# Three quantised layers of a resident decoder: key, value and weight-rounding work placed elsewhere, hidden tiles in three pieces, norms handed over by tile

## The chip, the cores and the metric

The kernel runs on one core of a Trainium2 chip. Time is device microseconds of one execution; less is better. Engines run their own instruction streams and meet through semaphores: TensorE (PE, with PEld for its weight loads), VectorE (DVE), ScalarE (ACT), GpSimd (POOL) and the DMA queues fed by SyncE (SP). Matmul results land in eight PSUM banks, written `bank[b][i]` here (two batches b, four banks i each).

## The reference

The input x is (2, 512, 128) in float32, and stays in the core's memory through eight residual layers. Each adds to x a function of a layer norm of x; the changed parts of the kernel serve the first five:

```python
x = x + xcond0(_layernorm(x), ctx, ...)   # 16-head attention over 77 context rows
x = x + bit_ffn(_layernorm(x))            # binary layer: rounded activations, three-valued weights
x = x + align(ctx, _layernorm(x), ...)    # windowed alignment attention, tanh(cat @ W_c.T)
x = x + fp4_ffn(_layernorm(x))            # 4-bit layer: blocks of 16 on the E2M1 grid
x = x + xcond2(_layernorm(x), ctx, ...)   # attention again
x = x + moe(_layernorm(x))
x = x + xcond3(_layernorm(x), ctx, ...)
x = x + local_transformer(_layernorm(x))  # two layers of local attention and a gated FFN

def bit_ffn(x):   # act_quant: max |row| / 127, round; weight_quant: mean |w|, round, clip to -1..1
    h = silu(act_quant(x) @ wq_gate.T) * (act_quant(x) @ wq_up.T)
    return act_quant(h) @ wq_down.T
def fp4_ffn(x):   # q = grid value of x / (max |block| / 6), times the scale
    h = silu(q(x) @ q(w_gate).T) * (q(x) @ q(w_up).T)     # 352 hidden columns
    return q(h) @ q(w_down).T
```

## The kernel before, in words

The whole network is one launch, written by hand, engine by engine: `STAGES` lists eleven stages, and each engine's block walks through them in that order, calling that stage's function (`bit_pe`, `bit_act`, `bit_dve` for stage 1, and so on). There is no scheduler, so the order of the calls in these functions is the order of the instructions on that engine. Tokens are in four tiles of 128 rows (NT = 4) for each of two batches (B = 2).

The stages that matter here are 0 and 4 (`x_*`, attention), 1 (`bit_*`, the binary layer), 2 (`mono_*`, alignment) and 3 (`fp4_*`, the 4-bit layer). In the profiled execution stage 1 runs from 57.7 to 91.9 us, stage 2 from there to 106.3, stage 3 to 160.1.

- Norms: VectorE computes statistics, GpSimd the power (`ln_pool`, L392), VectorE the four normalised tiles of a batch (`ln_apply`, L375); `y_ready[b]` rises once after the fourth. `yT_pe` (L405) then turns the four tiles on TensorE and ScalarE copies them out as `yT`.
- Keys and values of the three attention layers do not depend on x. `keys_pe` (L429, L431) and `values_pe` (L440, L441) make them on TensorE, each as a product with the context and then a product with a single row (the bias, or delta), two products for each slot or part; `keys_act`, `values_act` (L450 to L463) copy them out and `keys_pool`, `values_pool` (L485, L496) mask them. Those of the second attention are made at the start of stage 1, those of the third at the start of stage 3.
- Binary layer: `turn_y`, then for each tile a gate and an up product (`gate_up`, L930, L931), silu on ScalarE (L981), product on VectorE (`hidden`, L886), then for a whole batch the maxima (`scales`, a reduction over 2048 columns, L865) and the rounding (ScalarE L987 for batch 0, VectorE L902 for batch 1), then transposes (L939), copies (L992) and the down product (L946). `scales(0)` stands on VectorE ahead of all four `hidden(1, t)`.
- The rounding of the 4-bit weights: GpSimd divides, ScalarE takes sizes (`fp4w_size`, L1175), VectorE rounds (`fp4w_round`, L1181, L1182), GpSimd scales back (`fp4w_back_pool`, L1194): three weights, all in stage 2.
- 4-bit layer: `fp4_scale` (L1234 to L1237), `fp4_size` (L1243, ScalarE), `fp4_round` (L1248 to L1251), `gate_up` (L1327, L1328), silu (L1384), product (`gate`, L1275); the 352 hidden columns are turned in four pieces of 88 (`transposes`, L1340), copied (L1390) and multiplied (`down`, L1351).
- `keep_busy` (L398) issues 128x512 products of constants whose result nobody reads.

Of the kernel before, what the change touches and what calls it, by code (L numbers as in the profile page):

```python
# [8 lines left out]
ALU = mybir.AluOpType  # L9
# [27 lines left out]
FP4_R = FP4_I // FP4_C  # L37
E_N, DFF = 8, 256
# [17 lines left out]
def build(nc, A, packed, out):  # L56
    ctx = ExitStack()
    with ctx:
# [138 lines left out]
        wdT = wdT_buf[0:FP4_R, :].rearrange("p (c d) -> p c d", c=FP4_C)  # L197
# [169 lines left out]
        def ln_apply(dve, k, b):  # L367
# [6 lines left out]
            for t in range(NT):  # L374
                ins = v.tensor_scalar(to[:, t, :], from_[:, t, :], mv[b][:, t, 0:1], rstd[b][:, t:t + 1],  # L375
                                      ALU.subtract, ALU.mult)
            ins.then_inc(y_ready[b], 1)
# [22 lines left out]

        def yT_pe(pe, k, b, src, ready, value):
# [13 lines left out]
        KV_BANK = ((bank[0][0], bank[1][0]), (bank[0][1], bank[1][1]), (bank[0][0], bank[1][0]))  # L415
        V_BANK = ((bank[0][2], bank[0][3]), KV_BANK[1], KV_BANK[2])
        KV_V = (SLOTS * KEYS, SLOTS * KEYS + P)

        def keys_pe(pe, i):

            for b in range(B):
                if i == 1:
                    pe.wait_ge(x_done[b], 1)
                if i == 2:
                    pe.wait_ge(act_out[b], 2)
                kv = KV_BANK[i][b]
                for s in range(SLOTS):
                    dst = kv[:, s * KEYS:(s + 1) * KEYS]
                    te.matmul(dst, W["a_wk"][:, i, s * SROWS:(s + 1) * SROWS], W["a_ctx"][:, b, 0:KEYS],  # L429
                              start=True, stop=False)  # L430
                    ins = te.matmul(dst, W["a_unit"][0:1, 0:SROWS], W["a_delta"][0:1, b, :], start=False, stop=True)  # L431
                ins.then_inc(k_psum[b], 1)

        def values_pe(pe, i):

            for b in range(B):
                kv = V_BANK[i][b]
                for c0, c1, at, n in ((0, P, KV_V[0], P), (P, GK0, KV_V[1], V0)):
                    dst = kv[0:c1 - c0, at:at + n]
                    te.matmul(dst, W["a_ctx"][:, b, c0:c1], W["a_wv"][:, i, 0:n], start=True, stop=False)  # L440
                    ins = te.matmul(dst, ones_row[0:1, 0:c1 - c0], W["a_rows"][0:1, i, 0:n], start=False, stop=True)  # L441
                ins.then_inc(kv_psum[b], 1)

        def keys_act(act, i):
            for b in range(B):
                act.wait_ge(kv_psum[b], i + 1) if i else act.wait_ge(k_psum[b], i + 1)
# [86 lines left out]
        def x_pe(pe, k):  # L533
# [102 lines left out]
            yT_pe(pe, k, 0, Y[0], y_ready[0], LN_AT.index(k) + 1)  # L636
# [4 lines left out]
            yT_pe(pe, k, 1, Y[1], y_ready[1], LN_AT.index(k) + 1)  # L641
# [53 lines left out]
            if k + 1 in YT_AT:  # L695
                keep_busy(bank[0][0][:, :], 2)
                yT_pe(pe, k + 1, 0, (X if k == 6 else Y)[0], y_ready[0], LN_AT.index(k + 1) + 1)
# [6 lines left out]
        def x_act(act, k):  # L704
# [164 lines left out]
        def y_round(dve, b):  # L869

            dve.wait_ge(y_ready[b], LN_AT.index(1) + 1)
# [8 lines left out]
        def bit_dve(dve, k):  # L880
# [15 lines left out]
            for b in range(B):  # L896
                for t in range(NT):
                    hidden(b, t)
                scales(b)
# [13 lines left out]
        def bit_pe(pe, k):  # L913
# [7 lines left out]
            def gate_up(b, t):  # L921
                if t == 0:
                    pe.wait_ge(kv_sb[b], 2)
# [26 lines left out]

            keys_pe(pe, 1)
            words_pe(pe)
            values_pe(pe, 1)
# [4 lines left out]
            turn_y(1)  # L958
            for b in range(B):
                for t in range(2 - 2 * b, NT):  # L960
                    gate_up(b, t)
            for b in range(B):
                if b:
                    keep_busy(bank[0][0][:, :], 3)
# [6 lines left out]
        def bit_act(act, k):  # L971
# [23 lines left out]
            words_act(act)  # L995
            keys_act(act, 1)
# [1279 lines left out]
```

## Time and profile before

| | us |
|---|---|
| median of 3 runs (610.56 to 613.72) | 610.69 |
| the profiled execution | 610.68 |
| its span, first to last instruction | 608.9 |
| mean granted clock of TensorE, as a share | 0.952 |

The page gives busy time by engine, and the span in 40 slices. A timeline row is start, duration, engine, line, operation, output and inputs, the count of merged instructions, and in square brackets the idle time before it with what ended it. A float32 product shows as two instructions. PEclk is the granted TensorE clock as a share of 2.4 GHz: 0.5 is 1.2 GHz. A few matmul records are missing from the trace (the first L930 among them).

### The profile page before, as it was taken

The numbers are of one execution on the slowest core, as the hardware profiler recorded it, in microseconds if no ns is written. First come the engines' busy times: TensorE is split into PE (matmuls) and PEld (weight loads), VectorE is DVE, ScalarE is ACT, GpSimd is POOL, SyncE is SP. The second block draws the span as 40 slices with busy tenths as digits, with TensorE's granted clock in tenths as the row PEclk, the third lists the DMA queues.
The fourth block names the chain that finished last, engine by engine and source line by source line (L and its number), as shares of the span: only waits on it lengthen the run. The fifth ranks groups of instructions, "written<-read, shape, count | busy, mean of one in ns | idle before, by whom it ended". The sixth has DMA issues, their size and how long they took to land. (4 is left out here: it accounts for less than half of the span.)

```text
span 608.9 us, 9755 instructions
## 1 busy us (share of the span) xinstructions
PE 533.6 (88%) x3857; PEld 348.6 (57%) x3858; DVE 387.9 (64%) x891; ACT 261.4 (43%) x571; POOL 131.6 (22%) x153
## 2 busy tenths in 40 slices
PE   5899687877889899999989889989889889978897
PEld 3546355545663546666654546667764466667754
DVE  5787868778485765545776779924453499544452
ACT  2164564424246232222136365456653445366641
POOL 4731202300100100000131157830010177500010
PEclk9999769677899899999999999989999999989999
DMA  8400000000000000000150000500000000500000
GB/s 297 188 2 1 1 2 0 1 0 0 2 1 2 0 1 1 1 1 0 42 213 1 0 1 0 120 5 2 2 2 0 1 1 8 117 1 3 2 1 36
DMA packets 6088, 16.09 MB, mean 26 GB/s; under 512 B 2144, under 2 KB 3177, under 8 KB 5274
## 3 DMA queue, kind: packets, MB, share of 16 engines
q1 hardware_dynamic: 6042, 15.46, 8.0%
q8 instruction: 31, 0.51, 0.4%
q14 instruction: 15, 0.12, 0.1%
HBM read 11.20 MB, written 0.52 MB: 19 GB/s over the span
## 5 line engine op out<-in xcount | busy, mean ns | idle before, releaser
L392 POOL TENSOR_TENSOR rstd<-veps,neg_half 128x4 f32<-128x4 f32 x20 | 20.8, 1041 | 359.7 <-DVE veps L357 359.7
L1596 POOL TENSOR_TENSOR rotAbuf<-qnbuf,wdT_buf 128x512 f32<-128x512 f32 x32 | 47.7, 1512 | 41.4 <-issue 29.6
L1630 PE MATMUL bank<-late_buf,yT 128*128 128x512 f32 x96 | 44.7, 600 | 7.4 <-ACT yT L1766 4.4
L1484 ACT ACTIVATE big<-bank,w_mb 128x512 f32<-128x512 f32 x32 | 22.0, 687 | 59.5 <-PE bank L1424 59.5
L1544 DVE SCALAR_TENSOR_TENSOR big<-bank,w_mb,big 128x512 f32<-128x512 f32 x32 | 24.0, 750 | 33.0 <-ACT big L1484 33.0
L1833 ACT ACTIVATE prT<-bank,mx 128x128 f32<-128x128 f32 x128 | 34.5, 394 | 11.6 <-DVE mx L1920 11.6
L1904 DVE TENSOR_TENSOR rotBbuf<-qnbuf,wtmp 128x512 f32<-128x512 f32 x32 | 39.2, 1265 | 0.1
L1920 DVE TENSOR_REDUCE mx<-bank 128x4 f32<-128x512 f32 x32 | 20.6, 686 | 27.8 <-PE bank L1692 27.8
L750 DVE TENSOR_REDUCE qnbuf<-bank 128x8 f32<-128x616 f32 (+1 forms) x36 | 35.4, 1012 | 3.0 <-PE bank L550 2.1
L1461 PEld LDWEIGHTS bank<-late_buf,big 128*128 128x128 f32 x256 | 30.6, 192 | 6.6 <-issue 6.5
L1424 PE MATMUL bank<-yT,late_buf 128*128 128x512 f32 x64 | 33.6, 607 | 0.0
L1423 PE MATMUL bank<-yT,late_buf 128*128 128x512 f32 x64 | 33.2, 600 | 0.0
L1630 PEld LDWEIGHTS bank<-late_buf,yT 128*128 128x128 f32 x96 | 16.8, 189 | 25.7 <-issue 13.5
L1461 PE MATMUL bank<-late_buf,big 128*128 128x128 f32 x256 | 31.0, 276 | 0.5 <-ACT qbuf L1492 0.5
L590 PE MATMUL bank<-qbuf,Kg 32*128 32x512 f32 (+2 forms) x144 | 30.6, 623 | 0.1
L550 PEld LDWEIGHTS bank<-Kg,qbuf 32*128 32x128 f32 x384 | 22.9, 184 | 7.9 <-DVE qnbuf L750 3.3
L550 PE MATMUL bank<-Kg,qbuf 32*128 32x77 f32 (+1 forms) x384 | 26.8, 324 | 0.2
L1814 ACT ACTIVATE qbuf<-bank 128x512 f32<-128x512 f32 x16 | 9.6, 597 | 39.3 <-PE bank L1658 39.3
L1737 PE MATMUL bank<-big,sS 128*64 128x65 f32 x512 | 21.6, 238 | 5.3 <-ACT sS L1842 5.3
L1654 PEld LDWEIGHTS bank<-w_keys,rotAbuf 128*128 128x128 f32 x128 | 15.8, 191 | 16.2 <-POOL rotAbuf L1596 13.0
L1877 DVE TENSOR_REDUCE ss<-prT 128x16 f32<-128x1024 f32 x16 | 19.4, 1211 | 8.5 <-ACT prT L1775 8.5
L398 PE MATMUL bank<-w_keys,ones_sq 128*128 128x512 f32 x52 | 24.5, 606 | 0.0
(303 smaller groups left out, 1181.3 us busy)
## 6 DMA issues: line engine op xcount, KB each, us to landing
late_buf<-in_mL SPq DMA_DIRECT2D x3, 1024.0 KB
big<-big SPq DMA_DIRECT2D x4, 520.0 KB, 5.7
big<-big SPq DMA_DIRECT2D x4, 390.0 KB, 3.8
late_buf<-in_lLqkv SPq DMA_DIRECT2D x1, 1536.0 KB, 6.6
w_keys<-in_keys SPq DMA_DIRECT2D x1, 979.5 KB
w_query<-in_query SPq DMA_DIRECT2D x1, 768.0 KB, 7.0
late_buf<-in_lLw SPq DMA_DIRECT2D x1, 682.0 KB, 8.6
X<-in_x SPq DMA_DIRECT2D x2, 256.0 KB, 5.2
```

Of the source, the lines that this page charges most:

```text
L398: te.matmul(dst, ones_sq[:, :], ident[:, :].rearrange("p (a c) -> p a c", a=1).to_broadcast([P, 4, P]), start=True, stop=True)
L550: ins = te.matmul(to[g][:, c0:c1], qT[b][rows, s, t * P:(t + 1) * P], Kg[i][b][rows, c0:c1], start=True, stop=True)
L590: te.matmul(bank[0][n % RING][0:c1 - c0, :], Kg[i][b][rows, c0:c1], qT[b][rows, s, :], start=True, stop=True).then_inc(s_psum[b], 1)
L750: v.tensor_reduce(Mx[b][:, t, groups[0]:groups[-1] + 1, R_MAX:R_MAX + GS], banks[t % 2 if b == 0 else 1][:, groups[0]:groups[-1] + 1, 0:GK ...
L1423: te.matmul(bank[b][0][:, :], W["mL1"][:, e, f * P:(f + 1) * P], yT[b][:, :], start=True, stop=True)
L1424: te.matmul(bank[b][1][:, :], W["mL2"][:, e, f * P:(f + 1) * P], yT[b][:, :], start=True, stop=True)\
L1461: ins = te.matmul(bank[b][2][:, t * P:(t + 1) * P], big[b][:, at:at + P], W["mL3"][:, e, f, :], start=(f == 0), stop=(f == EC - 1))
L1544: v.scalar_tensor_tensor(out=big[b][:, at:at + S], in0=bank[b][1][:, :], scalar=W["mb2"][:, e, f:f + 1], in1=big2[b][:, (2 + c % 2) * S:(3 ...
L1596: gp.tensor_tensor(rotA[b][:, a, :, :], qn[b][:, a, :, :], tabC[:, t, a:a + 1, :].to_broadcast([P, LH, LD]), ALU.mult)\
L1630: ins = te.matmul(bank[b][j][:, :], yT[b][:, t * P:(t + 1) * P], W["lLqkv"][:, l, j * LHD:(j + 1) * LHD], start=True, stop=True)
L1833: ins = sc.activation(Pn[b][f][:, c * P:(c + 1) * P], bank[b][f][:, c * P:(c + 1) * P], ACT.Exp, bias=mx[b][:, at:at + 1])
L1904: ins = v.tensor_tensor(rotB[b][:, :, :, h * H2:(h + 1) * H2], qn[b][:, :, :, (1 - h) * H2:(2 - h) * H2], tabS[:, t, :, h * H2:(h + 1) * H ...
```

## The change

1. `keys_pe` and `values_pe`: the single-row product comes first and once, over both slots or parts (154 or 224 columns), so that there are three products where four stood.
2. The second attention's values go from stage 1 to stage 2 on TensorE, ScalarE and GpSimd; its keys stay in stage 1 behind `words_pe`, and GpSimd masks them in stage 2. The third attention's keys and values stay on TensorE in stage 3 but use other banks; ScalarE copies them behind two silus instead of at the stage's start, and GpSimd masks them behind the norm of stage 4.
3. Rounding of the first 4-bit weight goes on VectorE into stage 1, the sizes of all three on ScalarE to stage 1's start.
4. Binary layer: six of eight `hidden` tiles come ahead of `scales(0)`; the gate-and-up order and `keep_busy` places change (five there, none of the three ahead of batch 1's transposes).
5. 4-bit layer: pieces of 128, 128 and 96 columns; the order of down products and transposes of batch 1 changes; one `keep_busy`.
6. `y_ready[b]` rises after each normalised tile, and `turn_normed` turns each tile as it comes.

```diff
-            ins.then_inc(y_ready[b], 1)
+                v.tensor_scalar(to[:, t, :], from_[:, t, :], mv[b][:, t, 0:1], rstd[b][:, t:t + 1],
+                                ALU.subtract, ALU.mult).then_inc(y_ready[b], 1)
...
+        def turn_normed(pe, k, b, src):
+            for t in range(NT):
+                pe.wait_ge(y_ready[b], normed(k, t))
+                ins = te.transpose(bank[b][3][:, t * P:(t + 1) * P], src[:, t, :], ident[:, :])
+            ins.then_inc(yT_psum[b], 1)
...
                 if i == 2:
-                    pe.wait_ge(act_out[b], 2)
+                    pe.wait_ge(act_out[1], 2 + 2 * b)
...
+                    if i == 1 and n == 7:
+                        act.wait_ge(kblk_ready[b], NX)
+                        act.wait_ge(vblk_ready[b], NX)
...
             for b in range(B):
-                if b:
-                    keep_busy(bank[0][0][:, :], 3)
...
         def mono_dve(dve, k):
-            for j in range(2):
-                fp4w_round(dve, j)
+            fp4w_round(dve, 1)
...
-            keep_busy(bank[0][1][:, :], 2)
+            values_pe(pe, 1)
+            keep_busy(bank[0][1][:, :], 1)
...
         def fp4_act(act, k):
-            keys_act(act, 2)
-            values_act(act, 2)
...
+            for half in range(2):
+                down(0, half)
+            for half in range(2):
+                transposes(1, half)
+                down(1, half)
...
                 if k == 1:
+                    fp4w_back_pool(pool, 0)
+                if k == 2:
                     keys_pool(pool, 1)
+                    fp4w_back_pool(pool, 1)
                     values_pool(pool, 1)
+                    fp4w_back_pool(pool, 2)
+                if k == 4:
+                    keys_pool(pool, 2)
+                    values_pool(pool, 2)
```

TensorE at the start of stage 1, from the last product of stage 0 to the first transposes of Y; before:

```order
L628 MATMUL bank<-w_query,qbuf 128x128 x6
L429 MATMUL bank<-w_keys 128x77
L431 MATMUL bank<-w_lines 128x77
...
L1063 MATMUL bank<-monobuf,w_c_wa 128x77
L1064 MATMUL bank<-w_c_wc,w_keys 77x128
L440 MATMUL bank<-w_keys 128x128
L441 MATMUL bank<-w_lines,ones_row 128x128
...
L918 MATMUL bank<-w_keys,big 128x128 x4
```

and now:

```order
L1093 MATMUL bank<-w_c_wc,w_keys 77x128
L438 MATMUL bank<-w_lines 128x154
L441 MATMUL bank<-w_keys 128x77 x2
L438 MATMUL bank<-w_lines 128x154
L441 MATMUL bank<-w_keys 128x77 x2
L399 MATMUL bank<-w_keys,ones_sq 128x512 x2
L942 MATMUL bank<-w_keys,big 128x128 x4
```

Twenty products stood ahead of the transposes (L918, now L942); twelve stand there now, two of them the constant ones of `keep_busy`, and the words (L1063, L1064) come first.

VectorE in stage 1, from the scales of Y to the rounding of batch 1; before:

```order
L877 TENSOR_SCALAR deq<-aclip,wmean 128x4 x2
L886 SCALAR_TENSOR_TENSOR big<-bank,deq,big 128x512 x4
L865 TENSOR_REDUCE amax<-big 128x4
...
L886 SCALAR_TENSOR_TENSOR big<-bank,deq,big 128x512 x4
L865 TENSOR_REDUCE amax<-big 128x4
...
L902 TENSOR_SCALAR big<-big,qs 128x512 x4
```

and now:

```order
L894 TENSOR_SCALAR deq<-aclip,wmean 128x4 x2
L903 SCALAR_TENSOR_TENSOR big<-bank,deq,big 128x512 x2
L1209 SCALAR_TENSOR_TENSOR f4w<-big,f4w 88x512
L1210 SCALAR_TENSOR_TENSOR f4w<-big,f4w 88x512
L903 SCALAR_TENSOR_TENSOR big<-bank,deq,big 128x512 x4
L882 TENSOR_REDUCE amax<-big 128x4
...
L903 SCALAR_TENSOR_TENSOR big<-bank,deq,big 128x512 x2
L882 TENSOR_REDUCE amax<-big 128x4
...
L926 TENSOR_SCALAR big<-big,qs 128x512 x4
```

Two tiles of batch 1 moved ahead of the first reduction, and a weight's two rounding steps (L1209, L1210) moved in.

ScalarE at the start of stage 3; before:

```order
L1145 ACTIVATE table<-zeros 128x1
L450 ACTIVATE rotAbuf<-bank,kbias_0,kscale 128x77
L451 ACTIVATE Kg_0<-bank,kbias_0,kscale 128x77
...
L463 ACTIVATE Vc_1<-bank 77x4x8
L1243 ACTIVATE big<-big 128x512
```

and now:

```order
L1173 ACTIVATE table<-zeros 128x1
L1270 ACTIVATE big<-big 128x512
...
L1410 ACTIVATE big<-bank 128x352
L1270 ACTIVATE big<-big 128x512
L1410 ACTIVATE big<-bank 128x352
L463 ACTIVATE rotAbuf<-bank,kbias_0,kscale 128x77
```

The ten copies of keys and values stood ahead of the first size (L1243, now L1270) and stand behind the second silu (L1410) now.

## Rows read from the trace of the kernel before

**Rows 1.** The page: busy time, share of the span and count by engine

```profile
PE 533.6 (88%) x3857; PEld 348.6 (57%) x3858; DVE 387.9 (64%) x891; ACT 261.4 (43%) x571; POOL 131.6 (22%) x153
```

**Rows 2.** Stretches by granted clock: busy us and count by engine, then PEclk

```profile
65.24:72.06 6.82, 4.94 (x14) 2.24 (x16) 4.18 (x9) 4.79 (x13) 1.78 (x5) 0.50 0.00 0
...
75.48:85.72 10.24, 8.22 (x38) 5.51 (x39) 8.15 (x17) 8.16 (x12) 0.00 (x0) 0.50 0.00 0
...
109.61:130.09 20.48, 16.49 (x49) 10.71 (x48) 15.19 (x37) 6.61 (x19) 4.95 (x8) 0.50 0.00 1
...
153.98:157.40 3.42, 3.42 (x18) 3.33 (x17) 1.09 (x8) 1.18 (x2) 1.01 (x1) 0.50 0.03 7
```

**Rows 3.** TensorE in order of time: start, us, instruction, idle before

```profile
57.74 0.34 PE L429 MATMUL bank<-w_keys 128*128 128x77 f32 x2
...
60.63 0.45 PE L1063 MATMUL bank<-monobuf,w_c_wa 128*128 128x77 f32 x2
...
84.69 3.31 PE L398 MATMUL bank<-w_keys,ones_sq 128*128 128x512 f32 x6
87.84 1.04 PE L939 MATMUL bank<-w_keys,big 128*128 128x128 f32 x8
...
97.40 2.03 PE L1108 MATMUL bank<-monobuf,yT 128*128 128x77 f32 x16
...
153.80 1.80 PE L1340 MATMUL bank<-w_keys,big 128*88 128x128 f32 x8 [4.94 <-DVE big L1251]
155.39 4.70 PE L1351 MATMUL bank<-wdT_buf,qbuf 88*128 88x128 f32 x32
```

**Rows 4.** VectorE in order of time, binary layer

```profile
61.83 0.87 DVE L874 TENSOR_SCALAR big<-Y,qs 128x128 f32<-128x128 f32 x4
...
65.17 1.50 DVE L874 TENSOR_SCALAR big<-Y,qs 128x128 f32<-128x128 f32 x4
...
68.63 1.48 DVE L886 SCALAR_TENSOR_TENSOR big<-bank,deq,big 128x512 f32<-128x512 f32 x2 [1.44 <-ACT big L981]
...
72.88 2.29 DVE L865 TENSOR_REDUCE amax<-big 128x4 f32<-128x2048 f32 x1
...
79.47 0.75 DVE L886 SCALAR_TENSOR_TENSOR big<-bank,deq,big 128x512 f32<-128x512 f32 x1 [0.53 <-ACT big L981]
...
91.94 1.13 DVE L907 SCALAR_TENSOR_TENSOR X<-bank,deq,X 128x128 f32<-128x128 f32 x4 [4.35 <-PE bank L946]
```

**Rows 5.** GpSimd in order of time, masks of keys and values beside it

```profile
65.39 0.57 POOL L485 TENSOR_TENSOR Kg<-rotAbuf,w_keys 128x231 f32<-128x231 f32 x1 [0.95 <-ACT Kg L451]
65.92 0.34 POOL L496 TENSOR_TENSOR Va<-rotAbuf,w_keys 128x96 f32<-128x96 f32 x1
```

**Rows 6.** ScalarE in order of time, binary layer

```profile
75.62 0.81 ACT L987 ACTIVATE big<-big,up_round,qs 128x512 f32<-128x512 f32 x1 [2.07 <-DVE qs L867]
77.48 0.69 ACT L981 ACTIVATE big<-bank,deq 128x512 f32<-128x512 f32 x1 [1.05 <-PE bank L931]
```

**Rows 7.** VectorE in order of time, alignment layer

```profile
98.80 1.43 DVE L1182 SCALAR_TENSOR_TENSOR f4w<-big,f4w 88x512 f32<-88x512 f32 x1
100.16 0.85 DVE L1080 TENSOR_REDUCE mx<-bank 128x4 f32<-128x308 f32 x2
```

**Rows 8.** VectorE in order of time, 4-bit layer

```profile
116.28 0.95 DVE L1248 SCALAR_TENSOR_TENSOR big<-big 128x512 f32<-128x512 f32 x1 [1.76 <-ACT big L1243]
...
130.61 0.53 DVE L1275 TENSOR_TENSOR big<-bank,big 128x352 f32<-128x352 f32 x1 [1.15 <-ACT big L1384]
...
152.85 0.89 DVE L1251 TENSOR_TENSOR big<-big,sS 128x704 f32<-128x704 f32 x1
...
160.12 0.69 DVE L1283 TENSOR_TENSOR X<-X,bank 128x512 f32<-128x512 f32 x1 [4.99 <-PE bank L1351]
```

**Rows 9.** TensorE in order of time, the last stage's norm

```profile
586.90 0.66 PE L405 MATMUL bank<-w_keys,Y 128*128 128x128 f32 x4 [0.58 <-DVE Y L375]
587.40 10.46 PE L1972 MATMUL bank<-yT,late_buf 128*128 128x512 f32 x24
```

More of the change, by code:

```diff
@@ L895, in bit_dve @@
             y_round(dve, 1)
[L896 to L899, printed above, removed]
+            hidden(0, 0)
+            hidden(0, 1)
+            fp4w_round(dve, 0)
+            hidden(0, 2)
+            hidden(0, 3)
+            hidden(1, 0)
+            hidden(1, 1)
+            scales(0)
+            hidden(1, 2)
+            hidden(1, 3)
+            scales(1)
             dve.wait_ge(scaled[1], 1)
@@ L958, in bit_pe @@
             turn_y(1)
-            for b in range(B):
-                for t in range(2 - 2 * b, NT):
-                    gate_up(b, t)
-            for b in range(B):
-                if b:
-                    keep_busy(bank[0][0][:, :], 3)
+            gate_up(0, 2)
+            gate_up(0, 3)
+            gate_up(1, 0)
+            gate_up(1, 1)
+            pe.wait_ge(h_sb[0], 3)
+            keep_busy(bank[0][0][:, :], 1)
+            gate_up(1, 2)
+            gate_up(1, 3)
+            keep_busy(bank[0][0][:, :], 2)
+            for b in range(B):
                 for t in range(NT):
@@ L995, in bit_act @@
             words_act(act)
+            for j in range(3):
+                fp4w_size(act, j)
             keys_act(act, 1)
-            values_act(act, 1)
             turned_y(0)
@@ L1128, in mono_act @@
         def mono_act(act, k):
-            for j in range(3):
-                fp4w_size(act, j)
             for b in range(B):
                 yT_act(act, k, b)
+            values_act(act, 1)
             for b in range(B):
@@ L1312, in fp4_pe @@
             values_pe(pe, 2)
+            for b in range(B):
+                pe.wait_ge(kv_sb[b], 2)
             fp4w_pe(pe)
@@ L1322, in gate_up @@
                     pe.wait_ge(w4T_sb, 1)
-                    pe.wait_ge(kv_sb[b], NX)
+                    if b:
+                        for other in range(B):
+                            pe.wait_ge(kv_sb[other], NX)
                 if t >= 2:
@@ L1348, in down @@
                     pe.wait_ge(hqT_sb[b], HQ + t + 1)
[L1349 removed]
+                    for c, hc in enumerate(FP4_CH):
                         at = t * 512 + c * P
[L1351 to L1352 removed]
+                        ins = te.matmul(bank[b][2][:, t * P:(t + 1) * P], qbuf[b][0:hc, at:at + P], wdT[0:hc, c, :],
+                                        start=(c == 0), stop=hc != P)
                 if half:
@@ L1367, in fp4_pe @@
             gate_up(1, 3)
-            for b in range(B):
-                if b:
-                    transposes(1, 0)
-                    transposes(1, 1)
-                for half in range(2):
-                    down(b, half)
+            for half in range(2):
[3 more added lines that the diff above has]
+                down(1, half)
         def fp4_act(act, k):
-            keys_act(act, 2)
-            values_act(act, 2)
             def turned_y(b):
```

94 lines of the change are left out of this document (46 added, 48 removed).

## Prediction, made before the changed kernel ran

> **What bounds the kernel now.** I read the page first, then the stretches by granted clock, then the engines one by one from 57.7 us (the end of stage 0) to 160.1 us. TensorE is busy for 88% of the span and VectorE for 64% [rows 1], but in the three changed stages neither is simply full: the end is set by a chain that changes engine many times, and TensorE runs a large part of it at the lower clock. Of the four stretches shown, 41 us in all, every one is at 0.50, so 1.2 GHz; in the longest, 109.61 to 130.09, VectorE has 15.2 of 20.5 us busy and TensorE 16.5 [rows 2]. The reader should see three kinds of loss: TensorE work of no urgency ahead of urgent work (eight key products from 57.74 to 60.63, 0.36 us each [rows 3]), engines that wait for an engine that does something else (brackets in [rows 8]: 1.76 and 1.15 us), and a tail in which VectorE waits 4.99 us for TensorE [rows 8].
>
> I walk the changed order with durations from rows and compare each milestone with the same one before. The profiled execution took 610.68 us around a span of 608.9, so it stands at the median (610.69) and no correction is needed.
>
> **Stage 0: 0.4 us.** Fewer single-row products save about 1.3 us of TensorE at the very start, but the norm of x is what is waited for; what counts is that each tile is turned when it comes (see norms). I take 0.4.
>
> **Stage 1, first half.** Ahead of the transposes of Y stood 20 products, 16 of them at 0.36 [rows 3]; now there are 4 word products, 6 key products and 2 constant ones, and ScalarE's value copies are gone. TensorE would be ready 1.4 us earlier; but now VectorE decides. GpSimd's masks [rows 5] no longer lie beside its rounding of Y, which took 1.50 us beside them and 0.87 alone [rows 4], so it is free at about 66.4 and its first hidden tile starts there and not at 68.63 [rows 4]. Then six hidden tiles at 0.74 (1.48 for two [rows 4]) and one weight's rounding at 1.4 [rows 7] take 5.8 us: the reduction for batch 0 starts at 72.2, not 72.88. From the scales (2.7 us later), ScalarE is the limit: it alternates rounding (about 0.72 start to start) and silu (0.62) [rows 6], so the last hidden tile comes at 77.6, against 79.47 [rows 4]: 1.9 us earlier, of which about 1.7 arrive at batch 0's last down product.
>
> **Stage 1, batch 1.** Before, three constant products ran from 84.69 to 87.84 [rows 3] ahead of the transposes, although batch 1 had been rounded by then: 3.15 us, now gone. Their work was the clock: in 75.48 to 85.72 it is 0.50 [rows 2], and batch 1 ran at full clock after them. Now its first half runs at 1.2 GHz: four transposes take 0.9 us instead of 0.5, which costs 1.2 us over the batch. Stage 1: 1.7 + 3.15 - 1.2 = 3.6. Bounds: full clock throughout 4.8; half clock to its end 2.6. I take the middle: before, the full clock came back while three constant products and nothing else ran, and batch 1's chain has few gaps.
>
> **Stage 2: 1.3 us.** VectorE reached the row maxima at 100.16 only because it was rounding two weights (second steps end there [rows 7]), while the score products had started at 97.40 [rows 3]. One rounding, 1.4 us, is gone. What is late next is TensorE: the values (6 products, 2.2 us) now stand ahead of the transposes, where they fill the wait for the norm (91.9 to 95.6) but leave it about 0.4 us late, which the tile-wise transposes give back. GpSimd's masks fall on VectorE's norm tiles here. Price: four VectorE tiles went from 0.87 to 1.50 beside two to five masks [rows 4, 5], so I take 0.4 off and add 0.3 for the last turned tile. Bounds 0.5 to 2.
>
> **Stage 3: 6.0 us.** (a) ScalarE copied keys and values first, and VectorE waited 1.76 us for its first size; the rounding behind it took 0.95 beside GpSimd, against about 0.70 alone [rows 8]. Both go: 2.0. TensorE's transposes wait for just this rounding, so the gate products follow it. (b) The 1.15 us before 130.61 is a wait for a silu [rows 8] whose product now comes ahead of batch 1's transposes; the moved copies (2.2 us on ScalarE) fit while VectorE rounds: 1.15, all or nothing. (c) From there to the last rounding, ended at 153.74 [rows 8], VectorE is nearly full, so three pieces for four (6 transposes per pair of tiles, not 8) are worth nothing there. (d) In the tail they are: 153.74 to 160.12 [rows 8] holds eight transposes (1.6), a copy, and 16 products as 32 instructions (4.5 us) [rows 3]. Now half of the down products come earlier, and of the rest three transposes, one copy, three more, one copy and 6 products are left, twelve instructions: 0.6 + 0.5 + 0.5 + 1.4 at full clock, 1.1 more at half. 6.4 becomes 3.0 to 4.2; I take 3.6, so 2.8. Sum 2.0 + 1.15 + 2.8 = 6.0.
>
> **Norms by tile, stages 4 to 10: 2.1 us.** The four transposes start 0.06 us after the last tile and the next product starts 0.50 after them [rows 9]. With three turned already, about 0.15 is left: 0.35 each, at six entries (stages 4, 5, 6, 7, 8, 10). An increment on each of the four tiles is free in the best case; the hidden tiles, which have one each, keep 0.74 [rows 4], so I take 0. Were it 0.05 on each of 80 tiles it would be 4 us less the slack, which is why the range leans up.
>
> **Third attention's masks behind stage 4's norm: -0.5.** Six GpSimd operations, two of 0.57 and four of 0.34 [rows 5], 2.5 us, now lie beside the four norm tiles of batch 1 in stage 4. Bounds: nothing, to 2.5 if VectorE stood still for all of them; by the nearest row, 0.63 for four tiles [rows 4], I take 0.5. ScalarE's new wait for these masks comes at its eighth exponential, about 15 us later, and holds nothing.
>
> The Trainium skill speaks against these moves: "SBUF — State Buffer", Who interferes with whom, says that when GpSimd and a VectorE operation of a two-port mode want the shared pair, the second fully blocks until the first is done. The rows show a slowdown of 0.63 for four tiles, not a wait for the whole group; by the rule taken over all the masks, the two norms would lose 2 us more each and the time would be 602.
>
> **Sum.** 0.4 + 3.6 + 1.3 + 6.0 + 2.1 - 0.5 = 12.9 us: 610.7 - 12.9 = **597.8**.
>
> **The rivals.**
> - *Forecast* (594.5 to 601): chance 0.54.
> - *The clock stays low* from 75.5 us into stage 2: the constant products that used to stand before batch 1, with which it came back, are gone. For: every changed stretch already fell to 0.50 after gaps [rows 2]. Against: batch 1's chain is nearly gapless. Seen scores, values and a constant product take 4.3 us at full clock and some 7.5 at half; the slack in front of them is 3.9. With 1.0 more in batch 1: 601 to 603.5. Chance 0.16.
> - *Masks block norms*: each of two norms waits for the whole mask group, 2.5 us less the 0.5 taken, 4 us in all: 602. Chance 0.06.
> - *A better clock*: the lower-clock stretch ahead of 72.06 [rows 2] goes because the constant products keep it up, and those that come after stage 4 fall elsewhere or away; 3.4 us at half clock cost 1.7 where TensorE bounds. Two or three of these: 591 to 594.5. Chance 0.15.
> - *Hidden anyway*: the moved work was off the chain, only removed waits of 3 to 5 us stay: 605 to 610. Chance 0.05.
> - *Slower*: the new gap in stage 3. TensorE has its weights turned at about 106.5 but waits for rounded Y until 111, then works in short bursts. If it stays at 1.2 GHz from there through the attention of stage 4 (which needs about 43 us, TensorE mostly full), TensorE-bound work loses half of its time: 16 us of such work would undo the gain of 12.9 and 3 more, so it decides once the low clock lasts about 32 us past 157.4. That gives 614 to 620. Against: before, a gap of 4.94 us [rows 3] cost one stretch of 3.42 us [rows 2]. Chance 0.04.
>
> **How the numbers follow.** The likeliest case gives 597.8. Below 592 I leave 0.08, above 603.5 0.12 (half hidden, slower, blocked masks in part): the range is 592 to 603.5. A measurement tells about 0.5% (3 us) from no change. Faster by more than that (under 607.6): forecast, low clock, masks, better clock and part of hidden, 0.93 of the cases as listed; since a walk through five engines leaves out what it does not see, I say 0.91. Same 0.05, slower 0.04.
>
> **What would show it.** Stage 1's end (the add of batch 1, 91.94 before [rows 4]) at about 88; the first maxima of stage 2 at about 95; no wait ahead of the first rounding in stage 3, the second layer's silu wait gone; the last add of stage 3 (160.12) at about 148.5; each transposes-to-product interval at a norm shorter by 0.35. The prediction is wrong if ScalarE, which got the sizes of all three weights ahead of its key copies, holds up the first gate product; if VectorE's reduction of batch 0, now behind one weight and two tiles more, starts after 73; or if granted clock stays at 0.50 between 86 and 100.

## The result, and the profile after

The changed kernel takes **598.33 us** (median of 4 runs, 596.82 to 599.76) where the kernel before, timed beside it, takes 612.21. The ratio, estimated over the runs, is 0.9748 (the two medians alone give 0.977), 95% interval 0.970 to 0.9795, so 2.0 to 3.0% faster. The profiled execution took 598.61 us around a span of 596.8; of the span 12.1 us went (608.9 before). The prediction was 597.8. Ratios leave out executions more than 1.5% above the fastest of their kernel; medians do not. Lines moved by a few numbers: the norm (L375) is L377, its transposes (L405) L409, fillers (L398) L399.

The page after, busy time by engine, as [rows 1]:

```profile
PE 524.8 (88%) x3812; PEld 339.1 (57%) x3813; DVE 386.7 (65%) x891; ACT 260.0 (44%) x571; POOL 130.4 (22%) x153
```

Stretches of the changed kernel by granted clock (busy us and count of each engine, PEclk at the end), as [rows 2]:

```profile
63.35:66.76 3.41, 3.41 (x7) 1.39 (x6) 3.27 (x14) 0.93 (x4) 0.18 (x1) 0.50 0.00 0
...
80.41:87.24 6.83, 5.41 (x33) 4.55 (x33) 6.43 (x16) 5.84 (x9) 0.00 (x0) 0.50 0.00 1
87.24:107.70 20.46, 19.34 (x134) 15.04 (x134) 15.25 (x56) 9.79 (x25) 7.54 (x11) 1.00 0.00 1
107.72:117.96 10.24, 5.54 (x20) 3.72 (x19) 8.23 (x25) 2.38 (x6) 1.38 (x1) 0.50 0.00 0
...
145.27:148.68 3.41, 3.41 (x18) 3.35 (x17) 3.27 (x12) 0.26 (x2) 0.00 (x0) 0.50 0.00 0
```

TensorE is busy for 9 us less; what shrank more is time at 0.50. The four low stretches shown hold 24 us where the four of [rows 2] held 41 (all of them in stages 1 to 3: 31 after, 48 before), and all of stage 2 ran at full clock. TensorE of the changed kernel in order of time (start, us, instruction, idle before), as [rows 3]:

```profile
63.06 3.42 PE L399 MATMUL bank<-w_keys,ones_sq 128*128 128x512 f32 x4
66.27 0.85 PE L942 MATMUL bank<-w_keys,big 128*128 128x128 f32 x4
...
94.19 0.72 PE L409 MATMUL bank<-w_keys,Y 128*128 128x128 f32 x5
95.12 0.84 PE L409 MATMUL bank<-w_keys,Y 128*128 128x128 f32 x3 [0.20 <-DVE Y L377]
95.80 2.03 PE L1137 MATMUL bank<-monobuf,yT 128*128 128x77 f32 x16
...
113.34 1.12 PE L416 MATMUL bank<-w_keys,big 128*128 128x128 f32 x4 [4.01 <-DVE big L1278]
...
147.57 1.37 PE L1367 MATMUL bank<-w_keys,big 128*128 128x128 f32 x6
149.00 1.60 PE L1378 MATMUL bank<-wdT_buf,qbuf 128*128 128x128 f32 x12
```

A filler is a product of constants that `keep_busy` issues. The two new ones at 63.06 (four instructions) ran at half clock, and the transposes of rounded Y stood behind them. VectorE in order of time, as [rows 4, 7, 8]:

```profile
69.47 1.41 DVE L903 SCALAR_TENSOR_TENSOR big<-bank,deq,big 128x512 f32<-128x512 f32 x2 [1.51 <-ACT big L1009]
...
74.75 2.27 DVE L882 TENSOR_REDUCE amax<-big 128x4 f32<-128x2048 f32 x1
...
80.18 0.75 DVE L903 SCALAR_TENSOR_TENSOR big<-bank,deq,big 128x512 f32<-128x512 f32 x1 [0.53 <-ACT big L1009]
...
90.14 1.13 DVE L931 SCALAR_TENSOR_TENSOR X<-bank,deq,X 128x128 f32<-128x128 f32 x4 [1.85 <-PE bank L970]
...
92.70 2.87 DVE L377 TENSOR_SCALAR Y<-X,mv,rstd 128x128 f32<-128x128 f32 x8
...
96.86 0.48 DVE L1108 TENSOR_REDUCE mx<-bank 128x4 f32<-128x308 f32 x1
...
111.15 0.68 DVE L1275 SCALAR_TENSOR_TENSOR big<-big 128x512 f32<-128x512 f32 x1
...
123.94 0.52 DVE L1298 TENSOR_TENSOR big<-bank,big 128x352 f32<-128x352 f32 x1
...
146.43 0.89 DVE L1278 TENSOR_TENSOR big<-big,sS 128x704 f32<-128x704 f32 x1
...
150.64 0.69 DVE L1306 TENSOR_TENSOR X<-X,bank 128x512 f32<-128x512 f32 x1 [1.92 <-PE bank L1378]
...
152.76 2.99 DVE L377 TENSOR_SCALAR Y<-X,mv,rstd 128x128 f32<-128x128 f32 x8
```

The wait ahead of the first rounding (111.15, before 1.76) and the one ahead of the second gate product (123.94, before 1.15) are gone; the wait for the last add is 1.92 where it was 4.99.

**Stage by stage.** Each stage is measured from the start of its first norm instruction to that of the next stage, so a stage contains its own norm. "Low" is time at granted clock 0.50 in stages 1 to 3. Times of runs are medians; the ratio is to the kernel before, timed beside each.

| kernel | stage 0 ends | 1 | 2 | 3 | low, 1 to 3 | 4 | 5 | span | median us | ratio (95%) |
|---|---|---|---|---|---|---|---|---|---|---|
| before | 58.67 | 35.83 | 15.45 | 52.30 | 48 | 42.07 | 98.37 | 608.9 | 612.21 | |
| changed | 60.31 | 32.39 | 13.97 | 46.09 | 31 | 42.40 | 96.66 | 596.8 | 598.33 | 0.9748 (0.970-0.980) |
| e1 pairs | 60.21 | 34.09 | 20.27 | 46.86 | 51 | 43.81 | 96.65 | 606.0 | 606.01 | 0.9894 (0.984-0.995) |
| e2 whole norms | 58.15 | 31.50 | 16.62 | 46.96 | 41 | 44.12 | 98.53 | 603.5 | 604.26 | 0.9851 (0.980-0.990) |
| e3 masks early | 59.49 | 32.34 | 13.96 | 46.35 | 34 | 41.76 | 96.66 | 598.1 | 599.34 | 0.9758 (0.970-0.981) |
| e4 filler first | 56.91 | 31.56 | 16.60 | 47.00 | 41 | 42.40 | 96.65 | 596.4 | 598.81 | 0.9758 (0.971-0.981) |
| e5 no filler | 57.73 | 30.93 | 16.61 | 46.97 | 45 | 42.39 | 96.66 | 596.6 | 598.60 | 0.9740 (0.970-0.978) |
| e6 weight late | 58.80 | 31.92 | 15.53 | 46.94 | 38 | 42.39 | 96.66 | 597.5 | 600.51 | 0.9765 (0.972-0.981) |
| e7 tail order | 57.42 | 32.19 | 15.02 | 48.02 | 41 | 42.39 | 96.66 | 596.4 | 600.82 | 0.9782 (0.973-0.983) |
| e8 four pieces | 57.90 | 32.20 | 15.02 | 47.42 | 38 | 43.78 | 96.67 | 599.8 | 602.00 | 0.9799 (0.975-0.985) |
| e9 copies first | 58.20 | 30.45 | 15.04 | 46.88 | 35 | 43.81 | 96.67 | 595.2 | 598.32 | 0.9742 (0.969-0.979) |
| e10 before + tiles | 57.69 | 36.91 | 16.30 | 56.74 | 58 | 42.04 | 96.66 | 613.2 | 608.84 | 0.9899 (0.984-0.996) |
| e11 before + row first | 58.66 | 33.26 | 15.47 | 49.00 | 34 | 42.07 | 98.68 | 606.0 | 609.52 | 0.9927 (0.989-0.996) |
| e12 seven moves | 55.67 | 29.82 | 16.10 | 45.60 | 17 | 41.90 | 96.67 | 592.5 | 600.14 | 0.9771 (0.971-0.983) |

Between the two kernels the later stages differ by +0.33 (stage 6), -1.03 (7), +1.57 (8 and 9) and +0.36 us (10) of gain. With -1.64, 3.44, 1.48, 6.21, -0.33 and 1.71 for stages 0 to 5 this is the 12.1 us.

A single profile is one draw: stages 1 and 2 have the same code in the changed kernel, e3, e4, e7, e8 and e9, and together take 45.5 to 48.2 us there, by where the low stretches fall. So whole times carry the verdicts on a microsecond or two, and stage lengths are compared where their low time is alike. The changed kernel's own profile is a lucky draw in two stages: its stage 2 (13.97 with no low clock, 13.96 in e3) took 15.02 to 16.61 in e4, e5, e7, e8 and e9, and its stage 3 (46.09 with 20.5 us of low clock) took 46.94 to 47.00 in e4, e5 and e6 with 27 us of it, though the code of these stages is the same.

### The profile page after: what moved, and what is told of

The parts are those of the page before. It is cut to its first block and busy times, and to the rows that moved or that the text cites. A ratio compares the mean times of both kernels' runs of the same rounds, so it can differ in the third digit from the quotient of the medians.

```text
span 596.8 us, 9669 instructions
## 1 busy us (share of the span) xinstructions
PE 524.8 (88%) x3812; PEld 339.1 (57%) x3813; DVE 386.7 (65%) x891; ACT 260.0 (44%) x571; POOL 130.4 (22%) x153
## 5 line engine op out<-in xcount | busy, mean ns | idle before, releaser
L399 PE MATMUL bank<-w_keys,ones_sq 128*128 128x512 f32 x56 | 27.7, 625 | 0.5 <-DVE big L903 0.5
```

What stands on the lines that cost most here:

```text
L399: te.matmul(dst, ones_sq[:, :], ident[:, :].rearrange("p (a c) -> p a c", a=1).to_broadcast([P, 4, P]), start=True, stop=True)
```

## Experiments

Eleven undo or add one part, in the changed kernel (e1 to e9) or in the one before (e10, e11), and one tries for a better kernel. I had two theories beside the prediction's sum: that the parts add up, or that much of the gain comes through TensorE's clock.

**e1: the constants of keys and values product by product again.**

```
 for s in range(SLOTS):
+    dst = kv[:, s * KEYS:(s + 1) * KEYS]
+    te.matmul(dst, W["a_wk"][:, i, s * SROWS:(s + 1) * SROWS], W["a_ctx"][:, b, 0:KEYS],
+              start=True, stop=False)
+    ins = te.matmul(dst, W["a_unit"][0:1, 0:SROWS], W["a_delta"][0:1, b, :], start=False, stop=True)
```

(and the values likewise, with the one product ahead of the loop gone).

> The changed kernel with the key and value products of all three attentions written as pairs again (a product and its constant, piece by piece). Theory A, the thinner start keeps TensorE slow for longer: with pairs TensorE works 5.2 us ahead of the first norm instead of 3.8, the four query products of batch 1 take 1.98 us in all again (3.78 in the changed kernel), and stage 0 ends at 57.7 to 58.2 instead of 59.38; against it stand 0.6 us more in stage 1 and 0.3 in stage 2, so the whole comes out 0.5 to 1 us below the changed kernel. Theory B, where the clock rises at the start is chance and not this code: stage 0 ends between 57.7 and 59.6 whatever the order, and the whole is 0.5 to 1 us above the changed kernel.

606.01 us: 7.7 above the changed kernel (6.7 and 7.2 above e3 and e4, timed beside it), and more than half of the whole gain. Neither theory gave that. Stage 0 did not come back to 57.7 either (60.21, and its batch 1 queries took 3.78 us), so theory A falls. Most of the loss in the profile is in stage 2 (20.27 us), which the changed kernel's profile ran at full clock; stages 1, 3 and 4 are 1.7, 0.8 and 1.4 us longer. TensorE there, in order of time, and the stretches around it:

```profile
97.62 2.08 PE L399 MATMUL bank<-w_keys,ones_sq 128*128 128x512 f32 x2
99.49 1.92 PE L409 MATMUL bank<-w_keys,Y 128*128 128x128 f32 x8
101.33 3.67 PE L1137 MATMUL bank<-monobuf,yT 128*128 128x77 f32 x16
```

```profile
87.20:91.63 4.43, 3.23 (x36) 2.48 (x33) 2.65 (x14) 3.68 (x6) 1.01 (x1) 1.00 0.02 6
91.63:97.62 5.99, 5.99 (x23) 3.94 (x21) 5.65 (x22) 0.00 (x0) 2.10 (x3) 0.66 0.00 0
97.62:109.00 11.38, 11.17 (x51) 9.50 (x50) 4.86 (x12) 4.47 (x18) 2.47 (x6) 0.58 0.00 0
```

The value products take 4.76 us instead of 2.12 (from 92.86 to 97.62, from 91.18 to 93.30 in the changed kernel). The clock falls within them, the filler takes 2.08 instead of 1.05, and the transposes start 5.2 us after the norm instead of 1.5. VectorE then waits 4.84 us for the scores. The fall is not the pairs' alone: in e4 and e5, with one product ahead, it also came within the value products (at 87.70 and 87.82), and stage 2 took 16.6 us with 6.4 of low clock. So in these profiles 2.6 of the 6.3 us come with a low stretch whatever the layout, and 3.7 more came with the pairs, where 13.4 us were low. The runs show what the layout is worth in all; how the 7.7 us divide between the three attentions, and between longer products and clock, was not tried.

**e2: TensorE waits for a batch's whole norm.**

```
-for t in range(NT):
-    pe.wait_ge(y_ready[b], normed(k, t))
+pe.wait_ge(y_ready[b], normed(k))
+for t in range(NT):
```

> The changed kernel where TensorE waits for a batch's whole norm before it turns the first tile. Theory: each entry to stages 4, 5, 6, 7, 8 and 10 is 0.35 us later, so from the last norm of stage 3 on the kernel is 2.1 us longer, and stages 0, 1 and 2 give another 0.3 to 0.9 together. Rival, the turned tiles wait for ScalarE's copy of the whole batch anyway: under 0.3 us in all.

604.26: 5.9 us above the changed kernel, twice the theory. On the chain it is what was expected: stage 6 is 42.52 against 42.21, stage 10 24.41 against 24.04. One more part is the clock in stage 5 (98.53 against 96.66, of which 0.35 is the chain). The remaining 2 us or so are not located: the low stretches of its stages 2 and 4 also occur in runs that turn by tile. The same place of stage 5 in the kernel before, in e2 and in the changed kernel:

```profile
208.60:212.00 3.40, 2.93 (x7) 1.22 (x5) 2.40 (x9) 0.43 (x1) 0.00 (x0) 0.50 0.00 0
```

```profile
201.60:205.10 3.50, 3.12 (x7) 1.23 (x5) 2.43 (x9) 0.34 (x1) 0.00 (x0) 0.53 0.00 0
```

```profile
199.20:202.60 3.40, 2.71 (x16) 1.88 (x15) 3.26 (x12) 1.29 (x3) 0.00 (x0) 1.00 0.00 0
```

In all three profiles with whole norms (before, e2, e11) the clock is at 0.50 there and stage 5 takes 98.4 to 98.7; in all eleven by tile it takes 96.65 to 96.67. That this stretch goes with the norms by tile is shown by e2 and e10, each in one direction; why so little idle time decides it is not shown.

**e3: the third attention's masks in stage 3.** (`if k == 3:` for `if k == 4:` ahead of the two mask calls on GpSimd.)

> The changed kernel with the masks of the third attention ahead of stage 4's norm again, in stage 3, where GpSimd is free. Theory: the eight norm instructions of stage 4 take 2.35 us instead of 2.99 and stage 4's queries start 0.6 us sooner, since nothing of GpSimd stands beside them; 0.6 us below the changed kernel. Rival: the masks now stand beside VectorE's rounding in stage 3 and take 0.5 us or more there, so nothing is left.

The norm of stage 4, VectorE in order of time, is as expected:

```profile
152.14 2.35 DVE L377 TENSOR_SCALAR Y<-X,mv,rstd 128x128 f32<-128x128 f32 x8
```

It was 2.99 with the masks beside it, and stage 4 is 41.76 instead of 42.40. Stage 3 is 0.26 longer, with 3.4 us more of low clock. The whole, 599.34, does not resolve this: 0.6 us is below what the runs can tell.

**e4: a filler behind the first keys.**

```
 keys_pe(pe, 0)
+pe.wait_ge(consts, 2)
+keep_busy(bank[0][1][:, :], 1)
```

> The changed kernel with one more product of 512 columns (two instructions) behind the first keys, in the 1.37 us in which TensorE waits for the first norm. Theory A (the thinner start keeps TensorE slow): full clock by the query products of batch 1 (1.98 us for four), stage 0 ends near 57.7 instead of 59.38, 1.6 us below the changed kernel. Theory B (chance): no systematic change of the whole, stage 0's end anywhere between 57.7 and 59.6.

The four query instructions of batch 1 in the changed kernel, in e3 (same code up to here) and in e4, TensorE in order of time:

```profile
18.19 3.78 PE L555 MATMUL bank<-yT,w_query 128*128 128x512 f32 x4 [0.47 <-ACT yT L422]
```

```profile
18.63 1.98 PE L555 MATMUL bank<-yT,w_query 128*128 128x512 f32 x4 [0.49 <-ACT yT L422]
```

```profile
12.88 1.96 PE L555 MATMUL bank<-yT,w_query 128*128 128x512 f32 x4 [0.73 <-issue]
...
15.98 1.96 PE L555 MATMUL bank<-yT,w_query 128*128 128x512 f32 x4 [0.43 <-ACT yT L422]
```

The late rise in the changed kernel's profile was chance: e3 has it earlier with the same code. But a filler seems to move it: in e4 even the first batch's queries run at full clock (1.96; 3.35 to 3.75 in the nine profiles without it), and stage 0 ends at 56.91, the earliest but one. The whole is unchanged (598.81), as theory B has it: stage 2 of this profile met a low stretch and took 16.60 us instead of 13.97.

**e5: no filler ahead of stage 1's transposes.** (One line less: `keep_busy(bank[0][0][:, :], 2)` behind `keys_pe(pe, 1)`.)

> The changed kernel without the two fillers (four instructions) between the second attention's keys and the first turned tiles of stage 1. Theory: they ran at half clock from 63.06 to 66.48, the rounding they stand ahead of had ended at 64.26, and VectorE then waited 1.51 us for the first silu; without them the turned tiles start at 64.3 and stage 1 ends 1.5 us earlier. Rival, the fillers hold the clock: without them the stretch after 66.8 runs at half clock, the first hidden tile comes no earlier than at 69.5 and stage 1 is as long or up to 2 us longer.

Stage 1 is 30.93 us, 1.5 shorter, and VectorE's wait for the first silu is 0.33 instead of 1.51. The whole stays at 598.60. VectorE at the two places, then TensorE in stage 2, each in order of time:

```profile
65.70 1.48 DVE L903 SCALAR_TENSOR_TENSOR big<-bank,deq,big 128x512 f32<-128x512 f32 x2 [0.33 <-ACT big L1008]
...
95.46 0.48 DVE L1107 TENSOR_REDUCE mx<-bank 128x4 f32<-128x308 f32 x1 [2.61 <-PE bank L1136]
```

```profile
90.45 1.97 PE L399 MATMUL bank<-w_keys,ones_sq 128*128 128x512 f32 x2
92.21 1.92 PE L409 MATMUL bank<-w_keys,Y 128*128 128x128 f32 x8
```

Gained in stage 1, given back in stage 2, where filler and transposes ran at 1.2 GHz. The same happened in e4, whose stage 1 kept the filler, so it is where the low stretch falls and not this filler that decides; whether the filler has any use is open.

**e6: the first weight's rounding in stage 2 again.**

```
 hidden(0, 1)
-fp4w_round(dve, 0)
 hidden(0, 2)
...
 def mono_dve(dve, k):
+    fp4w_round(dve, 0)
     fp4w_round(dve, 1)
```

> The changed kernel with the first weight's rounding (1.4 us of VectorE) in stage 2 again, behind the norm. Theory, that of the prediction: stage 1 gains at most 0.6 us (the third hidden tile may start at 71.55 instead of 72.11, when its silu is done), stage 2 loses 1.4, and the sum is 0.8 to 1.4 us longer. Rival: stage 2's maxima wait for TensorE's products at half clock anyway, and the whole is unchanged or 0.6 us shorter.

600.51 us, 1.9 above e5 on the same chip. Stage 2 took 15.53 us with hardly any low clock (0.4 us) where the changed kernel took 13.97 with none: 1.56 lost, and 0.47 gained in stage 1, 1.1 in sum. The theory holds in size, though not cleanly: with the order of GpSimd changed too, the norm ran without masks beside it (2.36 us, not 2.87) and the second weight's last step took 1.47 us instead of 0.69 beside GpSimd.

**e7 and e8: the tail of stage 3.** e7 puts both transposes of batch 1 ahead of its products; e8 goes back to four pieces.

```
 for half in range(2):
     transposes(1, half)
+for half in range(2):
     down(1, half)
```

```
-FP4_CH = (128, 128, 96)
+FP4_CH = (88, 88, 88, 88)
```

> The changed kernel with both transposes of batch 1 ahead of both its last products at the end of stage 3, as before. Theory: the first half's last products (12 instructions, 2.7 us at half clock, 1.6 at full) then come after the last rounding, stage 3 is 1.6 to 2.7 us longer. Rival: ScalarE's two copies of the second half (1.4 us) must be waited for anyway and the first half's products fit under them: 0.2 to 1.0 us.

> The changed kernel with the 352 columns of the 4-bit layer in four pieces of 88 again instead of 128, 128 and 96. Theory: behind the last rounding stand 2 transposes and 4 products more at 0.11 to 0.23 us each, stage 3 is 0.6 to 1.2 us longer, and nothing else moves. Rival: as the transposes of batch 1's second half are the only ones behind the last rounding and ScalarE's copies take most of the rest, 0.3 us or less.

From the last rounding to the last add the changed kernel's profile needs 3.32 us (147.32 to 150.64), but its low clock ended 1.4 us after the rounding. Where it ended 3.2 to 3.4 us after it, as in e4, e5, e6 and e9, the same tail needs 4.12 to 4.24. That is what e7 and e8, with a low clock of that length, have to be held against. VectorE in e5:

```profile
145.02 0.89 DVE L1277 TENSOR_TENSOR big<-big,sS 128x704 f32<-128x704 f32 x1
...
150.12 0.69 DVE L1305 TENSOR_TENSOR X<-X,bank 128x512 f32<-128x512 f32 x1 [2.80 <-PE bank L1377]
```

In e7, TensorE and then VectorE, each in order of time:

```profile
145.33 1.54 PE L1367 MATMUL bank<-w_keys,big 128*128 128x128 f32 x6 [5.69 <-DVE big L1278]
146.66 3.83 PE L1378 MATMUL bank<-wdT_buf,qbuf 128*128 128x128 f32 x24
```

```profile
144.38 0.89 DVE L1278 TENSOR_TENSOR big<-big,sS 128x704 f32<-128x704 f32 x1
...
150.53 0.69 DVE L1306 TENSOR_TENSOR X<-X,bank 128x512 f32<-128x512 f32 x1 [3.86 <-PE bank L1378]
```

That is 5.26 us from the rounding's end at 145.27: 1.9 more than in the changed kernel's profile, but 1.05 more than in e5 (4.21), and stage 3 too is 1.0 to 1.1 longer (48.02 against 46.94 to 47.00, with 27 us of low clock each). So the order is worth about 1 us, the upper end of the rival, and not the theory's 1.6 to 2.7. In e8, VectorE:

```profile
144.87 0.89 DVE L1278 TENSOR_TENSOR big<-big,sS 128x704 f32<-128x704 f32 x1
...
150.42 0.69 DVE L1306 TENSOR_TENSOR X<-X,bank 128x512 f32<-128x512 f32 x1 [3.26 <-PE bank L1378]
```

The rounding ends at 145.76 and the add starts at 150.42: 4.66 us, 0.45 more than in e5 (1.3 more than in the changed kernel's profile), between theory and rival. e8's whole is 3.4 above e5, so more than its tail; stages 4 and 6 each held one low stretch there (43.78 and 43.62 us), for which e8 gives no cause.

**e9: ScalarE's copies of the third attention first.** (The two calls `keys_act(act, 2)` and `values_act(act, 2)` back at the head of `fp4_act`.)

> The changed kernel with ScalarE's copies of the third attention's keys and values at the head of stage 3 again. Theory, that of the prediction (front 1.76 us of wait, and ScalarE too late for the gate product later): stage 3 is 1.8 to 3 us longer. Rival, read from the changed kernel's trace: ScalarE is idle there from 105.4 to 109.87 and TensorE has the last value product done at 107.5, so with the shorter products the copies (2.8 us) fit ahead of the first size: 0 to 0.5 us; then it was the products and the norm, and not ScalarE's order, that cleared the front.

598.32 us, and stage 3 is 46.88 (46.94 to 47.00 in e4, e5, e6, with the same 27 us of low clock). ScalarE in order of time, where the copies end as the first size is wanted:

```profile
107.12 0.22 ACT L476 ACTIVATE Vc<-bank 77x32 f32<-77x32 f32 x1
107.20 0.66 ACT L1270 ACTIVATE big<-big 128x512 f32<-128x512 f32 x1
```

The rival holds: with the shorter products ScalarE's order is worth nothing that shows. The other half is in e1, where the products are pairs again and the copies go second: VectorE in stage 3 has neither wait there.

```profile
119.04 0.68 DVE L1275 SCALAR_TENSOR_TENSOR big<-big 128x512 f32<-128x512 f32 x1
```

**e10 and e11: one part alone in the kernel before.** e10 has only the increments and waits by tile; e11 has only the constant as one product ahead.

> The kernel before with the norms handed over tile by tile and nothing else changed. Theory A, that of the prediction: 0.35 us at each of six entries, 2.1 us less than before (a ratio near 0.9966). Theory B, from the undoing of it in the changed kernel (5.9 us): the shorter idle time of TensorE ahead of each stage also saves stretches at half clock, the one at the start of stage 5 in the first place (98.4 us with it, 96.7 without); 4 to 6 us less than before.

> The kernel before with each batch's key and value constants as one product ahead instead of one per piece, nothing else changed. Theory, from the undoing of it in the changed kernel (7.7 us): eight products fewer of about 0.4 us at half clock stand ahead of stage 1's first turned tiles and as many ahead of stage 3's copies; 3 to 7 us less than before, most of it before the third stage's norm. Rival: pairs cost only where the value products stand directly ahead of stage 2's turned tiles, which they do in the changed order alone; 1.5 us or less.

e10 took 608.84 against 613.67, 4.8 us less by the medians (6.4 without its longest execution) and 2.6 to 9.8 by the interval: theory B, and 2.1 lies just outside. Its profiled execution was that longest one (613.2 of span, 58 us of low clock in stages 1 to 3), yet stage 5 takes 96.66. e11 took 609.52, 4.2 us less (interval 2.3 to 6.6); the edit takes four products from each group of sixteen, not the eight that stand above. VectorE in stage 3 of e11, in order of time:

```profile
111.86 0.68 DVE L1248 SCALAR_TENSOR_TENSOR big<-big 128x512 f32<-128x512 f32 x1
...
154.27 0.69 DVE L1283 TENSOR_TENSOR X<-X,bank 128x512 f32<-128x512 f32 x1 [4.84 <-PE bank L1351]
```

The wait of 1.76 us is gone though ScalarE still copies first, and so is the one of 1.15; the tail's 4.84 stays. Stage 3 is 3.3 us shorter by the products alone (7 us less of it at low clock), and stage 1 2.6.

**e12: seven moves for a better kernel.**

```
+keep_busy(bank[0][1][:, :], 1)        # behind the first keys (e4)
+if k == 3: keys_pool(2), values_pool(2)   # masks (e3)
-keep_busy(bank[0][0][:, :], 2)        # ahead of stage 1's transposes
+keep_busy(bank[0][0][:, :], 1)
+keep_busy(bank[0][3][:, :], 1)        # between transposes in stage 1, one more ahead
-values_pe(pe, 1)                      # ahead of stage 2's transposes
+values_pe(pe, 1)                      # behind stage 2
+keep_busy(bank[0][0][:, :], 1)        # three times in stage 3
+copies(1, 0)                          # ahead of fp4_size(1, 2)
```

> The changed kernel with seven small moves: a filler behind the first keys, the third attention's masks in stage 3, one filler instead of two ahead of stage 1's turned tiles and two more in TensorE's idle time at the end of stage 1, the second attention's values behind stage 2 instead of ahead of its turned tiles, three fillers in stage 3's idle times, and ScalarE's first two copies of batch 1 ahead of its last size. Theory: stage 0 ends near 57, stages 1 and 2 together take 45.5 us or less (46.4 to 48.2 so far), stage 3 46 us or less and stage 4 0.6 us less; 2 to 4 us below the changed kernel. Rival: the fillers only move the stretches at half clock, and the value products of one row at the head of stage 3 delay its first gate product; 1 us below to 2 us above the changed kernel.

The profiled execution is the shortest of all (span 592.5, no low clock in stage 1), but it is one of two such: the six runs are 594.25, 596.68, 599.01, 601.27, 601.76 and 602.82, with a mean granted clock of 0.977 and 0.974 in the two shortest and 0.956 to 0.960 in the rest. By the median, 600.14, it is 1.8 us above the changed kernel, within what its rival gave. No version tried beats the changed kernel by more than the runs can tell.

## Why the prediction was right

The time was 0.5 us off. The sum says 12.9 us; the profiles differ by 12.1, and the medians by 13.9, since the kernel before took 612.21 beside the changed one and not 610.69. The mechanism was right in the main for stages 1 and 2 and for the tail of stage 3. It was wrong for the front of stage 3, where another cause gave the same size, and too small for the norms. That the sum came so near is partly luck.

- **Stage 0, 0.4.** In the profile it is -1.64: the full clock came one set of query products later. Over the seven profiles with this code (changed, e3, e5 to e9) it ends at 57.42 to 60.31, median 58.20 against 58.67 in the one profile of before. That fits 0.4, but with 2.9 us between the profiles it does not show it.
- **Stage 1, 3.6; measured 3.44.** Right in sum, wrong in its steps. "TensorE would be ready 1.4 us earlier" did not come: the two constant products took 3.42 us at half clock, against about 1.1 each in [rows 3], and the words waited 0.51 us for x, so the transposes started at 64.6 against 64.48 before. So the first hidden tile came 67.8 and the reduction 73.1 us after the same origin (1.64 off the rows), not 66.4 and 72.2, and my own bound of 73 was passed. e5 without them has the first hidden tile at 66.6. So the first part gave 0.9, not 1.7 (the rounding of batch 1 starts 23.4 us into the stage, 24.3 before). The second part, 3.15 less 1.2 forecast, gave 2.5: the wait for the last add is 1.85 where it was 4.35, and the low clock ended at 87.24. The add of batch 1 stands at 88.5, said 88. No run puts the three constant products or the order of the hidden tiles back, so this division rests on the traces alone.
- **Stage 2, 1.3; measured 1.48.** The rounding is worth about 1.5 there (e6); the masks beside the norm cost 0.52 (2.87 against 2.35), said 0.4. In five other profiles stage 2 met low clock and took 15.02 to 16.61, so a gain of 0.4 or a loss of 1.2: the match is a good draw.
- **Stage 3, 6.0; measured 6.21.** The size of (a) and (b) was right and their cause was incomplete. I gave 3.15 us to ScalarE's copies going second. e9 takes that back and loses nothing; e11 has the products alone and gains 3.3; e1 has ScalarE's order alone and no wait either. Either is enough: the copies were late because the products ahead of them were. Tail (d): said 2.8, measured 6.38 to 3.32, so 3.06, but 0.9 of it is a shorter low clock. Where the low clock is as long as before (e4, e5, e6) the tail needs 4.2, so 2.2 are gained, of which about 1.0 is the order (e7) and 0.4 the pieces (e8); the rest was not placed. Stage 3 is then 5.3 us shorter, not 6.2.
- **Norms by tile, 2.1: mis-sized.** On the chain 0.31 to 0.37 per entry is right (stages 6 and 10 in e2). The part is worth 5.9 us when undone and 4.8 when done alone. In stage 5 that is the clock too: 1.7 to 1.9 us, 0.35 of it on the chain, in every profile. That leaves about 2 us for which no place was found.
- **Masks behind stage 4's norm, -0.5;** measured -0.64 (2.99 against 2.35, e3). GpSimd's group of 2.5 us did not block VectorE as a whole. The Trainium skill's "SBUF — State Buffer", Who interferes with whom, gives the shared ports to whoever issues first for one whole instruction, and the other blocks meanwhile; read as a block over the group this would have been 2.5. The trace agrees with the page instruction by instruction. Beside the masks (POOL) the tiles become ready for TensorE's weight loads (PEld) one per mask:

```profile
155.01 0.35 POOL L509 TENSOR_TENSOR Va<-rotAbuf,w_keys 128x96 f32<-128x96 f32 x1
155.18 0.14 PEld L409 LDWEIGHTS bank<-w_keys,Y 128*128 128x128 f32 x1 [0.40 <-DVE Y L377]
155.31 0.35 POOL L509 TENSOR_TENSOR Vb<-rotAbuf,w_keys 103x96 f32<-103x96 f32 x1
155.49 0.14 PEld L409 LDWEIGHTS bank<-w_keys,Y 128*128 128x128 f32 x1 [0.17 <-DVE Y L377]
```

With the load before it at 154.65, they stand 0.53 and 0.31 us apart, beside masks that take 0.57 and 0.35 each; with no mask beside them eight tiles take 2.35 in all. A tile beside a mask comes ready just behind that mask, so the price is set by how many tiles lie beside masks.
- **Omitted: what the shape of the constant products does.** I priced it as 1.3 us hidden in stage 0 and as part of stage 1's front. Undone it costs 7.7 us, alone in the kernel before it gives 4.2. By the medians it is the largest single part, with the norms (5.9) next and the two not resolved from each other. The sum came out because I had booked much of it under other names: in e11 stage 3 gains 3.3 and stage 1 2.6, the places of the front of stage 3 and the head of stage 1.
- **Rivals.** "Clock stays low into stage 2" happened in part: in e2, e4 and e5 the clock came back and fell again within stage 2 (16.6 us). It cost 2.6 us there, and the time of e4 and e5 stayed at 598.6 to 598.8, not 601 to 603.5. The gap of 4.01 us in stage 3 lay inside 10.2 us at 0.50, and no low clock reached into stage 4 (in e1, e2, e8 and e9 one stretch of 3.4 us lay there).
- **The sum itself.** Undone one by one, the parts are worth more than the gain: 7.7 (e1) and 5.9 (e2) over the changed kernel, and 1.9, 2.2 and 3.4 (e6, e7, e8) over e5, are 21 us against 13.9. That several of them save the same low stretches would explain it; it was not tried with pairs of parts.

## What to carry to other kernels

Where a chain crosses engines, first ask what small products stand directly ahead of it on TensorE, and how many instructions they really are; twelve more short products over three attentions cost 7.7 us here, more than any other part undone. A part that shortens idle time of TensorE can be worth more than its own length by the clock it keeps, so price it once on the chain and once by the nearest low stretch. And with a clock that falls by luck, compare medians over runs: a single profile moved by 3 us in stage 0 and by 2.7 us in stages 1 and 2 with the same code. A part of 1 us read against one profile can be twice too large, as the tail's order was.

## What the runs showed of the hardware

- The clock can fall while TensorE is busy without a gap. In e1 all of 91.63 to 97.62 is busy, first with four instructions of one row and 308 columns and then with 16 of at most 128 columns, half of them of one row. The granted clock is 1.00 to 93.51 and 0.50 from there, 0.66 in the mean. In the 4.43 us before, 3.23 were busy. What sets the moment is not shown.
- At the start the column of granted clock reads 1.00 while instructions take twice as long (12.80 to 16.50 in the changed kernel and in e4: 3.75 us for four instructions of 512 columns at 12.89, 1.96 in e4). Durations tell the clock there, not the column.
- Identical code up to that point ran the four query instructions of batch 1 in 3.78 us in one execution (the changed kernel) and 1.98 in another (e3).
- A norm tile of VectorE beside a mask of GpSimd comes ready just behind that mask (weight loads at 154.65, 155.18 and 155.49, masks from 155.01 and 155.31). The eight tiles take 2.99 us with masks beside four of them and 2.35 with none (e3).
